# Attention in a two-layer transformer: two copies out of PSUM pass from ScalarE to VectorE, and the outputs' bank is cleared later

## The chip, the cores and the metric

The kernel runs on one core of a Trainium2 chip. The metric is the device time of one execution in microseconds (us); lower is better. The engines are TensorE (PE, with its weight loads as PEld), VectorE (DVE), ScalarE (ACT), GpSimd (POOL) and SyncE (SP, which issues most of the DMAs).

## The reference

Two layers, each of a cross-attention and a gated mixture of experts, on x of 4 x 512 x 256 with a context of 4 x 1601 x 256. The change touches only the attention, which in both layers has 16 heads of 16 columns:

```python
q, k, v = split(norm(x) @ Wq), split(ctx @ Wk), split(ctx @ Wv)    # layer 0 uses one matrix for all three
scores = einsum('bhqd,bhkd->bhqk', q, k) / sqrt(16)
attn = softmax(scores, axis=-1)                                    # over 1601 keys
out = einsum('bhqk,bhkd->bhqd', attn, v)
x = x + out.reshape(4, 512, 256) @ Wo
```

## The kernel before

The work of a layer's attention is cut into 16 units (`NU`), each of one batch row and four heads (`G`). One unit has 512 queries, 1601 keys in 13 tiles of 128 (`KT`; the last holds 65), and so 52 slots (`SLOTS`): slot n = 4t + j is key tile t of head j. A group is here the four slots from (t, 3) to (t + 1, 2). `attend` writes the order of each engine out by hand; engines meet only at semaphores.

- **Scores.** For each slot TensorE writes one score tile (128 keys x 512 queries) into one of three PSUM banks (`score`, line 852), and ScalarE turns it into weights with `Exp` (line 927). TensorE goes on to slot n only when the exponential of slot n - 3 is done.
- **Weighing.** At j = 2 of each tile TensorE multiplies the four weight tiles of the tile before with the values (`weigh`, line 827, eight matmuls) and adds into the outputs' bank `o_ps`. It waits for the last exponential of that tile, which is that of slot (t, 3) of the same group. The first weighing of a unit (slot 6) also waits on `o_free`, that is, until the outputs of the unit before have been copied out of that bank (line 860).
- **Maxima.** The softmax needs the maximum of each query before its unit begins. So TensorE also computes, one unit ahead, the scores with queries as rows, in 26 runs per unit (`max_run`, line 783), into two PSUM double banks (`run`), and VectorE reduces each run (`maximum`, lines 955 and 959). Run k + 2 can't start before maximum k is done (`run_free`). Two runs go out per group, one behind slot (t, 3) and one behind slot (t + 1, 1). A step works on maxima 8 to 25 of the next unit and 0 to 7 of the one behind it; the shorter kind (line 959) takes the last columns of four query blocks.
- **Turned maxima.** When a unit's maxima are whole, GpSimd splits them in two parts, TensorE turns them at slot 40 into a score bank (`turn_max`, line 803), and that bank is copied into `max_rows`, 8 x 512 (line 908). TensorE goes on to slot 42 only when this copy is done (`rows_ready`, line 851). SyncE then sends the rows into the query tile, where the next unit's scores subtract them.
- **Outputs.** When a unit's last weighing is done, its outputs are copied from `o_ps` to `o_sb` (line 914); TensorE turns them behind its sixth run of the next unit (`turn_out`, line 812), which waits for the fifth run's maximum, and VectorE divides by the sums (`normalize`, lines 972 and 974). Run 7 waits for that.

In the kernel before, both copies stand in ScalarE's queue: the one of the outputs behind the exponential of slot 3, the one of the turned maxima behind that of slot 39. `o_ps` is cleared by VectorE once per layer, ahead of all maxima (line 981).

Of the kernel before, what the change touches and what calls it, by code (L numbers as in the profile page):

```python
# [12 lines left out]
B, S, D = 4, 512, 256  # L13
# [6 lines left out]
KT = len(KTILES)  # L20
BANK = 512
KCH = [(k0, min(BANK, NKEY - k0)) for k0 in range(0, NKEY, BANK)]
G = 4
NG = H // G
NU = B * NG
# [14 lines left out]
SHIFT = 2  # L40
# [12 lines left out]
SLOTS = KT * G  # L53
RING = 3
# [29 lines left out]
def xattn_moe_kernel(nc, x, ctx, wq0, wo0, gate_w, w1, b1, w2, b2, w3, b3, sw1, sw2, sw3,  # L84
# [25 lines left out]
    def rows(w):  # L110
        return w.rearrange("(c p) n -> p c n", p=P)
# [15 lines left out]
    with whole:  # L127
# [532 lines left out]
        def attend(l, first, maxima, stored, merged, sorting):  # L660
# [3 lines left out]
            with ExitStack() as st:  # L664
# [22 lines left out]
                LEAD = 8  # L687
                EARLY = 4
                NORM_AT = 6
                TURN_AT = 10  # L690
                assert (LEAD + NORM_AT) % NRS == TURN_SLOT and MAXES % NRS == 0
                TURN = TURN_AT * G
# [5 lines left out]
                def turn_bank(u):  # L698

                    return score[(u * (SLOTS + 1) + TURN) % NS]  # L700
# [3 lines left out]
                with nc.Block() as block:  # L704
# [195 lines left out]

                    @block.scalar
                    def _(act):
                        def rows(v, bank, behind_rows):
                            act.wait_ge(rows_turned, v + 1)

                            if behind_rows:
                                act.wait_ge(shift_in, v * SHIFT * 16)
                            nc.scalar.copy(max_rows[:], bank[0:SHIFT * G, 0:S]).then_inc(rows_ready, 1)

                        def copy_out(u, behind):  # L910
                            act.wait_ge(pv_done, (u + 1) * KT + 3)
                            if behind:
                                act.wait_ge(o_turned, u)
                            nc.scalar.copy(o_sb[:], o_ps[:]).then_inc(o_free, 1)

                        def step(u, r, ahead, behind, second):
                            for t, (k0, kn) in enumerate(KTILES):

                                if t == KT - 1:
                                    act.wait_ge(pv_done, u * KT + 3)  # L920
                                elif t >= 2:
                                    act.wait_ge(pv_done, u * KT + t - 1 + 3)
                                else:
                                    act.wait_ge(pv_done, u * KT + t + 1)
                                for j in range(G):
                                    act.wait_ge(s_ready, u * SLOTS + t * G + j + 1)
                                    nc.scalar.activation(prob[(t % 2 if t < KT - 1 else 2) * G + j][0:kn, :],  # L927
                                                         score_bank(u, t * G + j, ahead)[0:kn, :], ACT.Exp, scale=SCALE
                                                         ).then_inc(exp_done, 1)
                                    if t == TURN_AT - 1 and j == G - 1 and ahead:  # L930
                                        rows(u + 1, turn_bank(u), True)
                                if t == 0 and behind:
                                    copy_out(u - 1, second)

                        act.sem_inc(exp_done, NS)
                        rows(0, score[0], False)
                        for u in range(RING):
                            step(u, u, True, u > 0, u > 1)
                        for i in range(1, LOOPS - 1):
                            for r in range(RING):  # L940
                                step(RING * i + r, r, True, True, True)
                        for u in range(RING * (LOOPS - 1), NU):
                            step(u, u % RING, u + 1 < NU, True, True)
                        copy_out(NU - 1, True)

                    @block.vector
                    def _(dve):
# [30 lines left out]
                        dve.sem_inc(run_free, NRS)  # L978
                        for r in range(RING):
                            dve.sem_inc(att_out[r], 16)  # L980
                        nc.vector.memset(o_ps[:], 0.0).then_inc(o_free, 1)

                        def step(u, r, runs, behind, k, done_before=LEAD):
                            for n in range(max(runs, 1)):
                                if n == min(NORM_AT, runs) and behind:
                                    normalize(u - 1, (r - 1) % RING, k)
                                if n < runs:
                                    ahead, at = divmod(done_before + n, MAXES)
                                    maximum(u + 1 + ahead, (r + 1 + ahead) % RING, at)

                        for n in range(MAXES):
                            maximum(0, 0, n)
                        for n in range(EARLY):
                            maximum(1, 1, n)
                        step(0, 0, MAXES + LEAD - EARLY, False, 0, EARLY)
# [5 lines left out]
                        for u in range(RING * (LOOPS - 1), NU):  # L1001
                            runs = min(MAXES, (NU - 1 - u) * MAXES - LEAD) if u + 1 < NU else 0
                            step(u, u % RING, runs, True, (u - 1) // RING)
                        normalize(NU - 1, (NU - 1) % RING, (NU - 1) // RING)


# [943 lines left out]
```

## Time and profile before

| | us |
|---|---|
| median of 3 runs | 2174.97 |
| lowest and highest run | 2165.87 and 2181.44 |
| the profiled execution's own time | 2167.28 |
| its span on the chip | 2165.5 |

The profiled execution is one execution of the program. Its span runs from the first instruction to the last; the rest of its time lies around it. Busy time counts an engine's instructions, not its waits. A timeline row gives the start, the duration, the engine and line, the operation with the tile it writes and those it reads, the count, and in brackets the idle time before it with what ended it. Rows of the same line that follow one another on an engine are merged, and matmuls overlap, so that one row's end can lie behind the next one's start.

### The profile page before, as it was taken

The page shows a single profiled execution, that of the slowest core. Times are in us where ns is not written, and L with a number is a line of the kernel's source. Part 1 is how long each engine was busy: PE and PEld are TensorE (multiplying, and loading weights), DVE is VectorE, ACT ScalarE, POOL GpSimd, SP SyncE. Part 2 cuts the span into 40 slices and gives each one's busy share as a digit, 9 for nine tenths or more (in the row PEclk, how much of TensorE's full clock was granted, in tenths as well). Part 3 has the DMA queues.
Part 4 walks back from the last instruction along what each step waited for, and adds up shares of the span by engine and source line. Part 5 has one row for each costly group of instructions (what it writes and reads, how often), then busy time and mean ns, then how long its engine had stood idle before and what let it go on. Part 6 is the DMA issues. An engine that isn't in the chain of part 4 may idle for free. (4 is left out here: it accounts for less than half of the span.)

```text
span 2165.5 us, 31711 instructions
## 1 busy us (share of the span) xinstructions
PE 1963.4 (91%) x11732; PEld 1135.6 (52%) x11732; DVE 1476.9 (68%) x2071; ACT 1195.7 (55%) x2299; POOL 272.1 (13%) x298
## 2 busy tenths in 40 slices
PE   6878999999999968879778799999999998699999
PEld 5753333333333356668667433333333334588888
DVE  4677888888888154456456888888888861754444
ACT  3315777777777722244323077777777775333332
POOL 1020000000000003612361200000000000033222
PEclk9877999999999978989889699999999999899999
DMA  5684564453533041153366743535353503000001
GB/s 206 252 218 66 71 151 66 60 68 57 72 53 45 23 127 32 59 194 94 102 248 222 182 64 57 71 55 73 53 75 50 83 4 74 15 15 30 19 12 39
DMA packets 109082, 187.08 MB, mean 86 GB/s; under 512 B 30018, under 2 KB 75754, under 8 KB 108804
## 3 DMA queue, kind: packets, MB, share of 16 engines
q1 hardware_dynamic: 103668, 168.15, 36.6%
q0 software_dynamic: 5264, 16.91, 2.3%
q8 instruction: 96, 1.57, 0.3%
q14 instruction: 54, 0.44, 0.1%
HBM read 114.41 MB, written 70.07 MB: 85 GB/s over the span
## 5 line engine op out<-in xcount | busy, mean ns | idle before, releaser
L927 ACT ACTIVATE a_prob<-a_score 128x512 f32<-128x512 f32 (+1 forms) x1664 | 870.4, 601 | 249.8 <-PE a_score L852 249.3
L955 DVE TENSOR_REDUCE a_part_max<-a_run 128x2 f32<-128x1024 f32 x768 | 906.8, 1221 | 146.8 <-PE a_run L783 146.7
L852 PE MATMUL a_score<-a_qst,a_kst 50*128 50x512 f32 (+1 forms) x1664 | 611.7, 453 | 7.4 <-ACT a_prob L927 3.4
L852 PEld LDWEIGHTS a_score<-a_qst,a_kst 50*128 50x128 f32 (+1 forms) x1664 | 269.3, 183 | 512.5 <-ACT a_prob L927 482.0
L783 PE MATMUL a_run<-a_kst,a_qst 48*128 48x512 f32 (+1 forms) x2048 | 508.3, 416 | 30.4 <-DVE a_part_max L955 22.1
L827 PE MATMUL a_o_ps<-a_prob,a_va 128*17 128x512 f32 (+1 forms) x3328 | 441.8, 603 | 3.0 <-ACT a_prob L927 0.9
L783 PEld LDWEIGHTS a_run<-a_kst,a_qst 48*128 48x128 f32 x2048 | 245.3, 194 | 105.7 <-DVE a_part_max L955 68.3
L720 POOL TENSOR_TENSOR a_max_cols<-a_neg_max,a_zero 128x16 fp32r<-128x16 f32 x32 | 7.1, 222 | 1073.8 <-DVE a_neg_max L965 1073.8
L1847 DVE TENSOR_TENSOR golden_hidden<-golden_sg,golden_ups 128x512 f32<-128x512 f32 x64 | 43.9, 688 | 125.9 <-PE golden_ups L146 84.7
L1798 ACT ACTIVATE golden_sg<-golden_gps 128x512 f32<-128x512 f32 x64 | 38.3, 598 | 147.7 <-PE golden_gps L146 147.6
L827 PEld LDWEIGHTS a_o_ps<-a_prob,a_va 128*17 128x17 f32 (+1 forms) x3328 | 56.0, 95 | 107.9 <-ACT a_prob L927 57.1
L146 PE MATMUL golden_gps<-xnT,golden_wT 128*128 128x512 f32 x384 | 102.4, 402 | 9.9 <-DVE golden_hidden L1847 5.5
L1821 POOL TENSOR_TENSOR golden_hT<-golden_hidden,golden_hT 128x512 fp32r<-128x512 f32 x64 | 82.9, 1296 | 208.6 <-ACT golden_hT L1804 208.6
L146 PE MATMUL golden_ups<-xnT,golden_wT 128*128 128x512 f32 x384 | 100.3, 396 | 0.0
L146 PE MATMUL p_kps<-p_cxT,p_wp 128*128 128x512 f32 (+1 forms) x384 | 84.3, 381 | 16.0 <-DVE p_parts L601 11.4
L146 PEld LDWEIGHTS golden_dps<-golden_wT,golden_hT 128*128 128x128 f32 x768 | 95.4, 188 | 2.9 <-POOL golden_hT L1821 0.2
L146 PE MATMUL golden_dps<-golden_wT,golden_hT 128*128 128x256 f32 x768 | 96.4, 281 | 0.0
L146 PEld LDWEIGHTS p_kps<-p_cxT,p_wp 128*128 128x128 f32 x384 | 69.7, 201 | 32.5 <-issue 18.8
L146 PEld LDWEIGHTS golden_gps<-xnT,golden_wT 128*128 128x128 f32 x384 | 70.8, 190 | 26.5 <-DVE golden_hidden L1847 5.7
L146 PEld LDWEIGHTS golden_ups<-xnT,golden_wT 128*128 128x128 f32 x384 | 72.6, 189 | 17.8
L972 DVE RECIPROCAL a_rsum<-a_run 128x16 f32<-128x16 f32 x32 | 7.9, 248 | 95.1 <-PE a_run L812 95.1
L496 ACT CAST p_cxT<-p_tps 128x512 fp32r<-128x512 f32 (+1 forms) x56 | 30.2, 542 | 76.5 <-PE p_tps L407 76.4
(251 smaller groups left out, 1957.8 us busy)
## 6 DMA issues: line engine op xcount, KB each, us to landing
a_kst<-kparts SPq DMA_DIRECT2D x192, 200.1 KB, 7.2
kparts<-p_parts SPq DMA_DIRECT2D x32, 800.5 KB, 8.9
vals<-p_vst SPq DMA_DIRECT2D x8, 1768.0 KB, 6.0
a_va<-vals SPq DMA_DIRECT2D x32, 442.0 KB, 11.1
a_qst<-qparts SPq DMA_DIRECT2D x192, 64.0 KB, 7.7
cx<-in_ctx SPq DMA_DIRECT2D x6, 1536.0 KB
qparts<-p_parts SPq DMA_DIRECT2D x32, 256.0 KB, 5.6
sorted_in<-so_nothing POOLq DMA_DIRECT2D x1, 5120.0 KB, 18.1
```

What stands on the lines that cost most here:

```text
L146: last = nc.tensor.matmul(dst, lhsT(a, c), rhs(b, c), start=(n == 0), stop=(n == len(terms) - 1))
L496: nc.scalar.copy(cxT[HIGH][:, :, k0:k0 + kn], tps[t2 % 2][:].rearrange("p (c n) -> p c n", c=C)[:, :, 0:kn]).then_inc(t_high, 1)
L720: step.link(nc.gpsimd.tensor_tensor(max_cols[:, :, :, 0, :], by_duo(neg_max), by_duo(zero), ALU.add))
L783: last = nc.tensor.matmul(bank[:, x, at:at + kn], qst[r][rows_, j, t * P:(t + 1) * P], kst[r][rows_, j, k0:k0 + kn], start=True, stop=True)
L827: last = nc.tensor.matmul(o_ps[32 * j:32 * j + VW, :], va[r][0:kn, t, j, :], prob[(t % 2 if t < KT - 1 else 2) * G + j][0:kn, :], start=(t ...
L852: nc.tensor.matmul(bank[0:kn, :], kst[r][at, j // DUO, k0:k0 + kn], qst[r][at, j // DUO, :], start=True, stop=True).then_inc(s_ready, 1)
L927: nc.scalar.activation(prob[(t % 2 if t < KT - 1 else 2) * G + j][0:kn, :], score_bank(u, t * G + j, ahead)[0:kn, :], ACT.Exp, scale=SCALE ...
L955: ins = nc.vector.reduce_max(part_max[r][:, at:at + DUO, a], run[n % NRS][:], AX_X)
L972: step.link(nc.vector.reciprocal(rsum[:], sums[:, :, :, HD]))
L1798: nc.scalar.activation(sg[half][:], gps[half][:], ACT.Silu).then_inc(s_done, 1)
L1821: nc.gpsimd.tensor_tensor(hT[b % 2][LOW][:, half, :], hidden[half][:], plain(hT[b % 2][HIGH][:, half, :]), ALU.subtract).then_inc(h_done, 1)
L1847: nc.vector.tensor_tensor(hidden[half][:], sg[half][:], ups[half][:], ALU.mult).then_inc(p_done, 1)
```

## The change

VectorE takes both copies of units that have a unit before or behind them; only the first turned maxima of a layer are still copied by ScalarE. `copy_out(u - 1)` stands in VectorE's queue ahead of the third maximum of step u (`OUT_AT`), and `rows(u + 1)` ahead of the 21st of 26 (`TURN * 26 // 52` = 20 maxima come before it; in a layer's first unit, with 30 maxima, 23 come before it; in the last but one, with 18, all of them). The outputs' bank is cleared behind the 26 maxima of the layer's first unit. What TensorE, GpSimd and SyncE do and wait for is unchanged.

```diff
+                OUT_AT = 2
...
                     @block.scalar
                     def _(act):
-                        def rows(v, bank, behind_rows):
-                            act.wait_ge(rows_turned, v + 1)
-
-                            if behind_rows:
-                                act.wait_ge(shift_in, v * SHIFT * 16)
-                            nc.scalar.copy(max_rows[:], bank[0:SHIFT * G, 0:S]).then_inc(rows_ready, 1)
-
-                        def copy_out(u, behind):
-                            act.wait_ge(pv_done, (u + 1) * KT + 3)
-                            if behind:
-                                act.wait_ge(o_turned, u)
-                            nc.scalar.copy(o_sb[:], o_ps[:]).then_inc(o_free, 1)
...
-                                    if t == TURN_AT - 1 and j == G - 1 and ahead:
-                                        rows(u + 1, turn_bank(u), True)
-                                if t == 0 and behind:
-                                    copy_out(u - 1, second)
...
+                        act.wait_ge(rows_turned, 1)
+                        nc.scalar.copy(max_rows[:], score[0][0:SHIFT * G, 0:S]).then_inc(rows_ready, 1)
...
                     @block.vector
                     def _(dve):
-                        nc.vector.memset(o_ps[:], 0.0).then_inc(o_free, 1)
+
+                        def rows(v, bank):
+                            dve.wait_ge(rows_turned, v + 1)
+                            dve.wait_ge(shift_in, v * SHIFT * 16)
+                            nc.vector.tensor_copy(max_rows[:], bank[0:SHIFT * G, 0:S]).then_inc(rows_ready, 1)
+
+                        def copy_out(u):
+                            dve.wait_ge(pv_done, (u + 1) * KT + 3)
+                            if u:
+                                dve.wait_ge(o_turned, u)
+                            nc.vector.tensor_copy(o_sb[:], o_ps[:]).then_inc(o_free, 1)
 
                         def step(u, r, runs, behind, k, done_before=LEAD):
-                            for n in range(max(runs, 1)):
+                            for n in range(runs + 1):
+                                if n == min(OUT_AT, runs) and behind:
+                                    copy_out(u - 1)
                                 if n == min(NORM_AT, runs) and behind:
                                     normalize(u - 1, (r - 1) % RING, k)
+                                if runs and n == min(TURN * max(runs, MAXES) // SLOTS, runs):
+                                    rows(u + 1, turn_bank(u))
                                 if n < runs:
                                     ahead, at = divmod(done_before + n, MAXES)
                                     maximum(u + 1 + ahead, (r + 1 + ahead) % RING, at)
 
                         for n in range(MAXES):
                             maximum(0, 0, n)
+                        nc.vector.memset(o_ps[:], 0.0).then_inc(o_free, 1)
                         for n in range(EARLY):
                             maximum(1, 1, n)
...
+                        copy_out(NU - 1)
                         normalize(NU - 1, (NU - 1) % RING, (NU - 1) // RING)
```

## Rows read from the trace of the kernel before

**Rows 1.** Windows: start:end, length, busy us of each engine, clock; layer 1's attention.

```profile
1247.00:1820.00 573.00, 561.68 (x3613) 223.13 (x3616) 452.34 (x432) 448.41 (x863) 6.67 (x30) 1.00 0.40 57
```

**Rows 2.** Timeline, a group in mid-unit: layer 1, unit 4.

```profile
1409.10 0.50 PE L852 MATMUL a_score<-a_qst,a_kst 50*128 50x512 f32 x1
...
1409.63 2.06 ACT L927 ACTIVATE a_prob<-a_score 128x512 f32<-128x512 f32 x4 [0.53 <-PE a_score L852]
...
1409.87 2.36 DVE L955 TENSOR_REDUCE a_part_max<-a_run 128x2 f32<-128x1024 f32 x2 [0.24 <-PE a_run L783]
1410.28 0.49 PE L852 MATMUL a_score<-a_qst,a_kst 50*128 50x512 f32 x1
1410.70 1.05 PE L827 MATMUL a_o_ps<-a_prob,a_va 128*17 128x512 f32 x8
1411.69 0.50 PE L852 MATMUL a_score<-a_qst,a_kst 50*128 50x512 f32 x1
...
1412.28 0.50 PE L783 MATMUL a_run<-a_kst,a_qst 48*128 48x512 f32 x1
```

**Rows 3.** Single tiles: line, operation, count, ns least/median/most, first and last start.

```profile
L914 ACT COPY a_o_sb<-a_o_ps x32: 580/580/585, 223.0 to 1820.8; 128x512 f32<-128x512 f32 x32
...
L981 DVE MEMSET a_o_ps<- x2: 485/485/485, 140.1 to 1210.4; 128x512 f32 x2
...
L908 ACT CAST a_max_rows<-a_score x32: 574/575/577, 171.9 to 1777.3; 8x512 fp32r<-8x512 f32 x32
```

**Rows 4.** VectorE's groups by line and form: count, busy us, mean ns, idle before.

```profile
L955 DVE TENSOR_REDUCE a_part_max<-a_run 128x2 f32<-128x1024 f32 x768 | 906.8, 1221 | 146.8 <-PE a_run L783 146.7
...
L959 DVE TENSOR_REDUCE a_part_max<-a_run 128x8 f32<-128x528 f32 x64 | 45.0, 704 | 15.1 <-PE a_run L783 15.0
...
L591 DVE COPY p_vst<-p_vps 128x256 f32<-128x256 f32 x48 | 18.2, 416 | 6.5 <-PE p_vps L424 6.4
```

**Rows 5.** Timeline, the copy of the outputs and their turning: layer 1, unit 4.

```profile
1393.11 2.36 DVE L955 TENSOR_REDUCE a_part_max<-a_run 128x2 f32<-128x1024 f32 x2 [0.20 <-PE a_run L783]
...
1395.64 2.36 DVE L955 TENSOR_REDUCE a_part_max<-a_run 128x2 f32<-128x1024 f32 x2 [0.17 <-PE a_run L783]
...
1395.89 0.58 ACT L914 COPY a_o_sb<-a_o_ps 128x512 f32<-128x512 f32 x1
...
1396.05 0.49 PE L852 MATMUL a_score<-a_qst,a_kst 50*128 50x512 f32 x1
...
1396.61 1.05 PE L827 MATMUL a_o_ps<-a_prob,a_va 128*17 128x512 f32 x8
...
1398.50 0.71 DVE L959 TENSOR_REDUCE a_part_max<-a_run 128x8 f32<-128x528 f32 x1 [0.51 <-PE a_run L783]
...
1399.36 0.63 PE L812 MATMUL a_run<-ident,a_o_sb 128*128 128x128 f32 x4 [0.35 <-DVE a_part_max L959]
```

**Rows 6.** Timeline, the turned maxima: layer 1, unit 4.

```profile
1420.23 2.43 DVE L955 TENSOR_REDUCE a_part_max<-a_run 128x2 f32<-128x1024 f32 x2 [0.24 <-PE a_run L783]
...
1420.76 0.57 ACT L908 CAST a_max_rows<-a_score 8x512 fp32r<-8x512 f32 x1 [0.16 <-PE a_score L803]
...
1421.48 0.47 PE L852 MATMUL a_score<-a_qst,a_kst 50*128 50x512 f32 x1
...
1423.63 2.36 DVE L955 TENSOR_REDUCE a_part_max<-a_run 128x2 f32<-128x1024 f32 x2 [0.97 <-PE a_run L783]
...
1424.04 0.49 PE L852 MATMUL a_score<-a_qst,a_kst 50*128 50x512 f32 x1
```

**Rows 7.** Timeline, VectorE behind the first 26 maxima of layer 0.

```profile
174.47 5.75 DVE L955 TENSOR_REDUCE a_part_max<-a_run 128x2 f32<-128x1024 f32 x5 [4.35 <-PE a_run L783]
```

**Rows 8.** Timeline and window, TensorE where layer 0's unit 3 begins.

```profile
292.37 0.50 PE L852 MATMUL a_score<-a_qst,a_kst 50*128 50x512 f32 x1 [1.14 <-DMA a_qst<-a_max_rows]
...
294.05 1.91 PE L827 MATMUL a_o_ps<-a_prob,a_va 65*17 65x512 f32 x8
```
```profile
290.00:300.00 10.00, 8.86 (x43) 2.97 (x36) 6.09 (x6) 5.79 (x11) 0.00 (x0) 0.66 1.01 365
```

## The prediction before the run

> **What bounds the kernel now.** The change lies wholly in the two attentions, so I first read the busy times of one of them by window [rows 1]: of 573.00 us TensorE is busy 561.68, VectorE 452.34, ScalarE 448.41, with the granted clock at 1.00, the higher level (2.4 GHz). The two engines between which work is moved are both idle for a fifth of the time and nearly alike. But TensorE's share doesn't mean that it is full, since its rows overlap; I read the order inside a group from the timeline instead.
>
> A group in mid-unit is a closed loop of two engines [rows 2]. Score (t, 3) starts at 1409.10. ScalarE, idle for 0.53 until then, starts its exponential at 1409.63; this takes 0.60 (most of its four together take 2.06). Score (t + 1, 2) follows at 1410.28, the weighing 0.42 behind it at 1410.70, and behind the weighing comes the next score (t, 3), at 1411.69: 2.59 us for the loop. What sets the pace is the latency of score, exponential, score, weighing. ScalarE waits 0.53 in each loop and VectorE 0.24. VectorE is close behind, though: its two maxima end at 1412.23, and the group's second run goes out at 1412.28 [rows 2], as soon as a bank is freed. So neither engine's sum of work counts here, only when a particular instruction is done.
>
> A unit has thirteen such groups and two places where the copies stand. I read both in the timeline.
>
> **The copy's price on VectorE.** The trace has no copy of 512 columns from PSUM on VectorE. Its copy of 256 columns from PSUM takes 416 ns, and the two kinds of reductions from PSUM differ by 1221 - 704 = 517 ns for 496 columns, 1.04 ns a column [rows 4]. So 416 + 256 x 1.04 = 683 ns; I take 0.68. As bounds I take 0.485, the clearing of this very bank, which only writes [rows 3], and 0.70, the reduction of 528 columns [rows 4]. ScalarE needs 0.58 for the outputs and 0.575 for the turned maxima [rows 3], so each copy becomes 0.1 longer.
>
> The Trainium skill (VectorE: DVE Perf Modes, the section on the TRN2 errata) gives 120 cycles plus one a column at 0.96 GHz for a copy out of PSUM, an estimate of 0.66 us, and for ScalarE 172 cycles plus one a column at 1.2 GHz, 0.57, with which our 0.575 agrees; no row here shows the first. With 0.66 the sum below would be some 0.7 us lower. The same skill (Advanced Engine Details and Errata, The Read-Write Bubble) places ScalarE closer to PSUM and VectorE closer to SBUF and advises to use them so; this speaks against the change by the 0.1 of each copy, no more.
>
> **Part 1, the outputs.** Before, ScalarE copies at 1395.89, behind the exponential of slot 3, until 1396.47. Slot 6 goes out at 1396.05 and the first weighing at 1396.61, 0.56 behind it [rows 5], where mid-unit it is 0.42 [rows 2]: the copy holds TensorE for 0.14. Afterwards VectorE copies between two pairs of maxima. The first pair ends at 1395.47 [rows 5], the last weighing of the unit before is over by then, and 0.68 later, at 1396.15 at the latest, the bank is free: ahead of 1396.47, when the weighing could go. The 0.14 is gained.
>
> What is queued behind this copy on VectorE? The second pair of maxima, at 1395.64 before. It starts at 1396.07 at the latest (successive reductions start 0.08 before the recorded end of the one ahead: two take 2.36, not 2.44 [rows 4, 5]) and ends near 1398.4 instead of 1398.00. Then the short maximum: it had waited 0.51 for its run until 1398.50 [rows 5], and with everything 0.14 earlier that run is there at 1398.36. VectorE is free at about the same moment, so the turning of the outputs, which waits for this maximum (1399.36, 0.35 idle [rows 5]), keeps the 0.14. The cover is that idle 0.51; a copy of 0.9 would spend it and give the 0.14 back. The sixth run waits for the second pair: 0.05 is spare.
>
> ScalarE's 0.58 itself buys nothing: its next exponentials wait for TensorE anyway [rows 2]. There are 15 such places in each layer, 30 in all: 30 x 0.14 = 4.2 us less, between 0 and 4.2.
>
> **Part 2, the turned maxima.** Here the copy is on the path now and stays there: the turned bank is full at 1420.76, ScalarE's 0.57 follows, and slot 42 goes out at 1421.48 [rows 6]. On VectorE nothing is in the way: the pair of maxima ahead of the copy is done 0.24 before 1420.23 [rows 6], at 1419.99, so VectorE stands and waits for the turning. From 1420.76 the copy takes 0.68, and slot 42 is 0.11 later.
>
> The new wait has something queued behind it: the two maxima that ran at 1420.23 for 2.43 now start at 1421.36 and end at 1423.72. What waits for them is runs 22 and 23. Run 22 needs the first, done at 1422.6, and goes out behind slot 43, later than that: no loss. Run 23 needs the second and goes out at 1423.78; its two matmuls need 0.23 each (spacing of starts), so that slot 46 follows at 1424.25, where 1424.04 [rows 6] plus the 0.11 would be 1424.15. That is up to another 0.10. VectorE's own delay ends there: it had 0.97 idle before 1423.63 [rows 6]. So 0.11 to 0.21 a unit; I take 0.15, and 30 x 0.15 = 4.5 us more. By the bounds of the copy: at 0.485 slot 42 is 0.09 earlier, 2.7 us less in all; at 0.70, with run 23 charged fully, 30 x 0.23 = 6.9 more. If VectorE's new wait costs a further 0.1 in each unit at a place that I haven't seen, that is 3 more.
>
> **The rest.** In each layer's first unit VectorE is late already and one maximum more stands ahead of the copy: between 0 and 1.22 [rows 4], I take 0.6, twice, 1.2 us. The last outputs of a layer are copied with nothing beside it: 2 x 0.1 = 0.2. The clearing (0.485 [rows 3]) moves into a gap in which VectorE waits 4.35 us for a run [rows 7], and before it ran ahead of the first run, where VectorE also had nothing to do: 0 both ways, and the first weighing that needs it comes later still. SyncE sends the rows 0.1 later, some ten slots ahead of the unit that reads them; nothing there.
>
> **Sum.** -4.2 + 4.5 + 1.2 + 0.2 = +1.7 us on the profiled execution's 2167.28 (span 2165.5), 0.1%. Against the median of the runs, 2174.97, which lies 7.7 above that execution, I forecast 2177, no change that can be measured: runs of this kernel spread over 15.6 us, so that about 1% (22 us) is what a measurement can tell from nothing.
>
> **Rivals.**
> - *VectorE becomes the bound (slower).* VectorE has only 0.24 us of idle time in a group [rows 2], and the second run of a group goes out the moment it frees a bank. If the idle 0.51 and 0.97 [rows 5, 6] aren't there to be used, because TensorE's order moves along with the delay, each unit pays the two copies (1.36) less two groups' slack (0.48): 0.9 x 30 = 27 us, 2202. It decides from the point where the copy and its wait delay a pair of maxima by more than the idle time before the next. For it speaks the second run's start 0.05 behind VectorE's end; against it, that both copies stand right ahead of the unit's two longest gaps. 8%.
> - *ScalarE's time is won (faster).* If exponentials are what the group waits for, taking 0.58 + 0.575 [rows 3] off ScalarE gives up to 1.155 x 30 = 35 us, 2140. Against it: ScalarE waits 0.53 for TensorE in a group [rows 2], so that it has time for each copy. 4%.
> - *The clock falls.* In layer 0's unit 3 TensorE stood 1.14 us for a DMA, and the weighing behind it took 1.91 instead of 1.05, the window's granted clock being 0.66 [rows 8], between the two levels because part of it is at 1.2 GHz. If the new wait let TensorE stand as long in each unit, the stand and two slow weighings (1.14 + 2 x 0.86 = 2.9) would cost 30 x 2.9 = 86 us, 2264. The longest new stand that I find is 0.2. 1%. The Trainium skill (TensorE: Matmul & The Clock Gate, What's actually happening) describes this as a gate with just these two levels, ruled by how busy the engine is, which agrees with these rows.
>
> **How the numbers follow.** 87% for my forecast, 8, 4 and 1% for the rivals. The sum's bounds run from -7 (a copy of 0.485: -4.2 - 2.7) to +10 (a copy of 0.70, part 1 without gain in half the units, the first units charged fully, the unseen 3: 6.9 - 2.1 + 2.4 + 0.2 + 3). With 6 us on either side for the spread of a median, where single runs lie up to 9 from theirs, that is 2162 to 2191, which leaves out the rivals' 13% and a little of my own case. Slower by over 1% is the first and third rival and little of my own case: 0.08. Faster by over 1% is the second: 0.04. The rest, 0.88, is within 1%.
>
> **What would show it.** Slot 6 to the first weighing should fall from 0.56 to 0.42. VectorE's copies should take 0.68 each; slot 42 should follow the turning by 0.11 more than before. VectorE should show a gap before the second copy and lose the 0.97 behind it. The mid-unit group should keep its 2.59, and a unit its length within 0.1. I am wrong if runs wait for maxima in most groups of a unit, or if the weighing of slot 6 now waits for VectorE.

## The result: some 0.3% faster, and most of it comes through the granted clock

The changed kernel takes 2162.76 us (median of 15 runs, 2157.66 to 2172.81) beside 2174.97 (15 runs) for the kernel before on the same chip: a ratio of 0.9951, 95% interval 0.9928 to 0.9973. Two more comparisons, on two other chips, gave 0.9975 [0.9953, 0.9996] and 0.996 [0.9935, 0.9984]. Over all runs with a clock on record, 39 of the changed kernel and 161 of the one before (the 15 of the first comparison have none), the means are 2164.4 and 2171.1, 6.7 us apart. Runs over 1.5% above the fastest of their kernel count as slow and are left out: two of the kernel before, and two of the twelve of outputs_in_quarters below, whose mean clock with them would be 0.9382 instead of 0.9414. I had forecast 2177, no change.

The two profiled executions don't show this: their spans are 2165.0 and 2165.5 us. What they show is that the instructions moved as worked out. VectorE's groups after the change by line and form (count, busy us, mean ns | idle us before):

```profile
L934 DVE TENSOR_REDUCE a_part_max<-a_run 128x2 f32<-128x1024 f32 x768 | 904.3, 1219 | 115.4 <-PE a_run L784 114.0
...
L938 DVE TENSOR_REDUCE a_part_max<-a_run 128x8 f32<-128x528 f32 x64 | 45.0, 704 | 2.5 <-PE a_run L784 1.3
...
L970 DVE COPY a_o_sb<-a_o_ps 128x512 f32<-128x512 f32 x32 | 21.8, 682 | 72.5 <-PE a_o_ps L828 72.5
L964 DVE CAST a_max_rows<-a_score 8x512 fp32r<-8x512 f32 x30 | 20.3, 678 | 26.5 <-PE a_score L804 26.5
```

The copies take 0.682 and 0.678 us where I had 0.68 from [rows 4]. The Trainium skill (VectorE: DVE Perf Modes, the section on the TRN2 errata) would have it at an estimated 0.66; the rows decide for 0.68. Of the idle time ahead of the reductions a part is used up, most plainly ahead of the short one (15.1 in [rows 4], 2.5 here; 146.8 and 115.4 for the long ones).

The copy of the outputs in layer 1's unit 4, the place of [rows 5], in the timeline after:

```profile
1394.85 0.68 DVE L970 COPY a_o_sb<-a_o_ps 128x512 f32<-128x512 f32 x1
...
1395.45 2.35 DVE L934 TENSOR_REDUCE a_part_max<-a_run 128x2 f32<-128x1024 f32 x2
1395.52 0.49 PE L853 MATMUL a_score<-a_qst,a_kst 50*128 50x512 f32 x1
1395.94 1.05 PE L828 MATMUL a_o_ps<-a_prob,a_va 128*17 128x512 f32 x8
...
1397.83 0.71 DVE L938 TENSOR_REDUCE a_part_max<-a_run 128x8 f32<-128x528 f32 x1
...
1398.69 0.63 PE L813 MATMUL a_run<-ident,a_o_sb 128*128 128x128 f32 x4 [0.34 <-DVE a_part_max L938]
```

Slot 6 goes out at 1395.52 and the first weighing at 1395.94, 0.42 behind it instead of 0.56; the idle 0.51 ahead of the short maximum is gone, and the outputs are turned 2.75 behind the first weighing, as before (1399.36 - 1396.61 in [rows 5]). The 0.14 is won and kept.

The turned maxima in the same unit, the place of [rows 6]:

```profile
1419.48 0.60 PE L804 MATMUL a_score<-ident,a_max_cols 128*8 128x128 f32 x4
...
1420.12 0.68 DVE L964 CAST a_max_rows<-a_score 8x512 fp32r<-8x512 f32 x1 [0.76 <-PE a_score L804]
...
1420.72 4.73 DVE L934 TENSOR_REDUCE a_part_max<-a_run 128x2 f32<-128x1024 f32 x4
1420.94 0.47 PE L853 MATMUL a_score<-a_qst,a_kst 50*128 50x512 f32 x1 [0.21 <-DVE a_max_rows L964]
...
1423.51 0.50 PE L853 MATMUL a_score<-a_qst,a_kst 50*128 50x512 f32 x1
```

VectorE stands 0.76 for the turning; slot 42 follows the start of the copy by 0.82 instead of 0.72; then come four maxima without a gap where [rows 6] has 0.97. Slot 46 is 2.57 behind slot 42, as before (2.56): run 23 delays nothing.

I read the length of a group as the time from the exponential of (t, 3) to that of (t + 1, 3). The medians over units 4 to 12 of both layers: the first group of a unit, which holds the first weighing, 2.74 before and 2.59 after; the group with the turned maxima 3.39 and 3.50; all 13 together 35.67 and 35.65. That is all that the order of the instructions changes in mid-layer. Over 30 units it is under 1 us and can't give 6.7.

### The profile page after: what moved, and what is told of

Same layout as the page of the kernel before. It is cut to its first block and busy times, and to the rows that moved or that the text cites. A ratio compares the mean times of both kernels' runs of the same rounds, so it can differ in the third digit from the quotient of the medians.

```text
span 2165.0 us, 31711 instructions
## 1 busy us (share of the span) xinstructions
PE 1965.5 (91%) x11732; PEld 1137.9 (53%) x11732; DVE 1509.6 (70%) x2133; ACT 1164.9 (54%) x2237; POOL 272.1 (13%) x298
## 5 line engine op out<-in xcount | busy, mean ns | idle before, releaser
L934 DVE TENSOR_REDUCE a_part_max<-a_run 128x2 f32<-128x1024 f32 x768 | 904.3, 1219 | 115.4 <-PE a_run L784 114.0
L784 PEld LDWEIGHTS a_run<-a_kst,a_qst 48*128 48x128 f32 x2048 | 240.5, 195 | 112.3 <-DVE a_part_max L934 76.5
L970 DVE COPY a_o_sb<-a_o_ps 128x512 f32<-128x512 f32 x32 | 21.8, 682 | 72.5 <-PE a_o_ps L828 72.5
```

The source lines that it names most:

```text
L784: last = nc.tensor.matmul(bank[:, x, at:at + kn], qst[r][rows_, j, t * P:(t + 1) * P], kst[r][rows_, j, k0:k0 + kn], start=True, stop=True)
L934: ins = nc.vector.reduce_max(part_max[r][:, at:at + DUO, a], run[n % NRS][:], AX_X)
L970: nc.vector.tensor_copy(o_sb[:], o_ps[:]).then_inc(o_free, 1)
```

## The experiments

The numbers of all runs are taken apart in one way. Each run lists its time and its mean granted clock. Within one kernel (345 runs, without the three kernels that fall most), a run whose clock is 0.001 lower takes 1.53 us longer, and this explains 89% of the spread. So a difference between two kernels can be split into one by the clock and one **at one clock**. "±" is a standard error.

| kernel | runs | mean us to before | mean clock | by the clock | at one clock |
|---|---|---|---|---|---|
| before | 161 | 0 | 0.9455 ± 0.0003 | 0 | 0 |
| outputs on VectorE | 36 | -8.9 | 0.9486 ± 0.0007 | -4.8 ± 1.2 | -4.2 ± 0.4 |
| turned maxima on VectorE | 25 | -2.6 | 0.9482 ± 0.0008 | -4.2 ± 1.3 | +1.7 ± 0.5 |
| changed kernel | 39 | -6.7 | 0.9485 ± 0.0004 | -4.7 ± 0.8 | -2.0 ± 0.4 |
| clearing alone | 12 | +3.6 | 0.9437 ± 0.0015 | +2.8 ± 2.3 | +0.9 ± 0.5 |

**The parts alone.** Three kernels take one part of the change each, on one chip with the kernel before run a second time under another name.

```diff
 # outputs_only: ScalarE keeps rows(); VectorE gets copy_out
+                                if n == min(OUT_AT, runs) and behind:
+                                    copy_out(u - 1)
 # rows_only: ScalarE keeps copy_out; VectorE gets rows
+                                if runs and n == min(TURN * max(runs, MAXES) // SLOTS, runs):
+                                    rows(u + 1, turn_bank(u))
 # clear_only: the memset of o_ps moves behind the first 26 maxima, nothing else
```

> The kernel before, unchanged, timed against itself. Theory 'places' (each copy's place in a unit decides: -0.14 us and +0.11 us a unit, some 1 us net over 30 units, and the rest of the measured -10.7 us isn't the copies' work but TensorE's granted clock outside them): the ratio is 1.000 and single runs spread over some 20 us, longer ones at a lower mean granted clock (0.943 to 0.953 over 15 us in the changed kernel's runs). Theory 'chance' (the -0.5% is only how the runs fell): this ratio strays from 1 by 0.3% or more.

> Only the copy of the outputs passes to VectorE; the turned maxima stay on ScalarE, the bank is cleared where it was. 'Places': the group with the copy falls from 2.73 to 2.59 us in every unit, the turned maxima's group stays at 3.39, units 35.53 instead of 35.67, -4.2 us or -0.2%. Rival 'clock' (this copy on ScalarE lets TensorE's clock fall in some executions): -0.5%, with a higher mean granted clock in the runs than the kernel before. 'Chance': anything within 0.4%.

> Only the copy of the turned maxima passes to VectorE. 'Places': the turned maxima's group rises from 3.39 to 3.50 us, units 35.78, +3.3 us or +0.15%. Rival 'clock' (it is this copy that gives the gain): -0.5% with a higher granted clock. Rival 'bound' (VectorE's wait holds the runs): units over 36.3, +20 us or more.

> Only the clearing of the outputs' bank moves behind the first 26 maxima. 'Places': VectorE is idle in both places, 0 us, ratio 1.000. Rival 'clock' (the order at a layer's start decides when the clock rises): -0.3 to -0.5%, with the first unit of a layer shorter (38.1 instead of 39.8 us) and the clock's rise earlier.

Measured: the kernel before against itself 1.001 [0.9988, 1.0033], the outputs 0.9965 [0.9939, 0.999], the turned maxima 0.9986 [0.9961, 1.001], the clearing 1.002 [0.9989, 1.0052]. Most of the gain belongs to the outputs; neither the clearing nor chance gives it. The single parts were run again on another chip, and the outputs beside the changed kernel on a third.

> The changed kernel once more, beside the others on one chip. So far its runs had a mean granted clock of 0.9487 against 0.9456 for the kernel before, and a time 1.59 us longer per 0.001 less clock; at one clock it was 1.8 us faster. Theory 'stand' (the output copy on ScalarE holds TensorE's first weighing of a unit for 0.14 us, and this tips the clock to its lower level in some units of some executions): clock 0.948 to 0.949 again, ratio 0.995 to 0.997. Theory 'chance': clock as before, ratio 0.999.

> The outputs' copy alone on VectorE, once more, as the candidate for the best of all: at one clock it was 4.0 us below the kernel before and some 2 to 3 below the changed one. 'Stand': clock 0.948 again, 0.996 of the kernel before. 'Phase' or 'chance': its clock may be anywhere from 0.944 to 0.950.

> The turned maxima's copy alone on VectorE, once more. It leaves the first weighing's stand as it was, yet its runs had a clock of 0.9489. 'Stand' alone: the clock falls back to 0.9456 within 0.0015 and the time is 2171 to 2176. If this copy raises the clock too, or the unit's length decides: 0.948 to 0.950 again, 2165 to 2168.

> The outputs' copy alone on VectorE, on one chip with the changed kernel. At one clock 2 to 3 us less than the changed one, at a clock 0.0006 lower: 0 to 3 us less in the mean, 2160 to 2163.

> The changed kernel, on one chip with the outputs' copy alone: 2163 to 2165, clock 0.9485, 0.995 to 0.9975 of the kernel before.

Measured: the changed kernel as told above; the outputs alone 0.9965 [0.9934, 0.9996] and 0.9951 [0.9926, 0.9976], the turned maxima alone 0.999 [0.9965, 1.0015]. At one clock the terms are what I worked out for the outputs and less than I took for the turned maxima. But 4.7 of the 6.7 us come with a higher clock, for which the prediction has no term.

**How long TensorE stands at the first weighing.** If the clock depends on that stand of 0.14 us, a longer one must cost far more than its length. Three kernels lengthen it, two with ScalarE's copy and one with VectorE's.

```diff
 # late_copy: from the kernel before, ScalarE's copy one exponential later
-                                if t == 0 and behind:
-                                    copy_out(u - 1, second)
+                                    if t == 1 and j == 0 and behind:
+                                        copy_out(u - 1, second)
 # outputs_in_quarters: from the kernel before, ScalarE's copy in four pieces of 128 columns
+                            for c in range(3):
+                                nc.scalar.copy(o_sb[:, c * P:(c + 1) * P], o_ps[:, c * P:(c + 1) * P])
+                            nc.scalar.copy(o_sb[:, 3 * P:S], o_ps[:, 3 * P:S]).then_inc(o_free, 1)
 # out_at_3: from the changed kernel, VectorE's copy one maximum later
-                OUT_AT = 2
+                OUT_AT = 3
```

> The kernel before with ScalarE's output copy one exponential later, behind slot 4's, so that the first weighing stands some 0.5 us longer. All theories: +0.48 us in 30 units at one clock, +14 us. 'Stand': the clock falls in many more units in the groups behind the copy, mean clock under 0.94, and the time rises by 25 us or more. Rival 'phase' (the odds of a fall move with any small change of a unit's length, either way): the clock stays between 0.944 and 0.950.

> The kernel before with ScalarE's output copy cut into four instructions of 128 columns: the first weighing stands longer than its 0.14 us, but less than the 0.63 of the later copy. 'Stand': the group with the copy at 2.85 to 3.0 us, +4 to 8 us at one clock, and a clock between the two, 0.93 to 0.944, with falls in more units behind the copy: together 2176 to 2200. 'Phase': +4 to 8 us and a clock of 0.944 to 0.950.

> The changed kernel with VectorE's output copy one maximum later (OUT_AT = 3): the copy can't begin before some 1396.8 in the clock of the rows of before, and the first weighing stands about 1.1 us. If the stand matters and not the engine that copies: +1.1 us in 30 units (33 us) and falls of the clock in half of the units or more, mean clock under 0.915, 2240 us or more. If ScalarE's part in the copy is what lets the clock fall: +33 us and a clock of 0.948.

Measured: late_copy 1.0349 [1.0312, 1.0386], outputs_in_quarters 1.0062 [1.003, 1.0095], out_at_3 1.0666 [1.0613, 1.0718]. The late copy in the timeline, layer 1's unit 6, and the granted clock in windows of it (start:end, length, busy us by engine, clock):

```profile
1511.12 0.59 ACT L914 COPY a_o_sb<-a_o_ps 128x512 f32<-128x512 f32 x1
...
1511.86 1.86 PE L827 MATMUL a_o_ps<-a_prob,a_va 128*17 128x512 f32 x8 [0.56 <-ACT a_o_sb L914]
...
1517.85 1.91 PE L827 MATMUL a_o_ps<-a_prob,a_va 128*17 128x512 f32 x8
```
```profile
1505.00:1511.50 6.50, 6.30 (x40) 2.29 (x36) 5.91 (x6) 5.44 (x11) 0.00 (x0) 1.00 0.14 36
1511.50:1520.00 8.50, 8.14 (x36) 3.41 (x38) 3.77 (x6) 3.49 (x7) 0.00 (x0) 0.53 1.06 121
1520.00:1540.00 20.00, 20.00 (x120) 8.44 (x119) 15.92 (x15) 14.52 (x28) 0.45 (x2) 0.86 0.30 49
```

TensorE stands 0.56 for the copy, and the weighing directly behind takes 1.86 instead of 1.05: the clock has gone from 1.00 to the lower of its two levels (1.2 GHz) and stays there for several groups. In units 4, 5, 9 and 10 the same stand is followed by no fall (36.2 us for the unit), in 1 to 3, 6 to 8 and 11 to 13 by one (39.9 to 41.2). VectorE's later copy does it in nearly every unit; here is one in the timeline of out_at_3:

```profile
1394.00 0.68 DVE L970 COPY a_o_sb<-a_o_ps 128x512 f32<-128x512 f32 x1
...
1394.83 1.91 PE L828 MATMUL a_o_ps<-a_prob,a_va 128*17 128x512 f32 x8 [1.05 <-ACT a_prob L915]
```

In order of the first group's length without a fall, the mean clocks are 0.9486 (outputs on VectorE, 2.59 us), 0.9455 (before, 2.74), 0.9414 (in quarters, 2.92), 0.911 (late copy, 3.22); and 0.883 where VectorE's late copy makes TensorE idle for 1.05. So it isn't the engine, it is the stand. The rival "phase", by which any small change of a unit's length moves the clock within 0.944 to 0.950, is out for the two late copies; the quarters alone would not exclude it (0.9414 ± 0.0017). Of the late copy's 75 us, its 0.48 a unit (3.22 - 2.74) explains 14. The Trainium skill (TensorE: Matmul & The Clock Gate, A second HAM failure mode) tells of a kernel whose short, frequent idle times between groups of matmuls let the clock swing between its two levels; these rows agree in that the stands are short, though here there is one in a unit of some 36 us.

**Is it there at 0.14 as well?** The kernel before has that stand, and its profiled execution shows no such fall. Of the seven other traces with that stand, six show falls at first weighings. The clearing alone, layer 0's unit 6, in the timeline, and windows of it:

```profile
403.55 0.58 ACT L914 COPY a_o_sb<-a_o_ps 128x512 f32<-128x512 f32 x1
403.71 0.50 PE L852 MATMUL a_score<-a_qst,a_kst 50*128 50x512 f32 x1
...
404.27 1.86 PE L827 MATMUL a_o_ps<-a_prob,a_va 128*17 128x512 f32 x8
...
410.27 1.91 PE L827 MATMUL a_o_ps<-a_prob,a_va 128*17 128x512 f32 x8
```
```profile
402.00:404.00 2.00, 2.00 (x16) 0.85 (x8) 1.84 (x2) 1.45 (x4) 0.00 (x0) 1.00 0.27 67
404.00:405.00 1.00, 0.93 (x5) 0.16 (x8) 1.00 (x2) 1.00 (x4) 0.00 (x0) 0.69 1.02 152
405.00:406.00 1.00, 1.00 (x8) 0.00 (x0) 0.65 (x1) 0.61 (x2) 0.00 (x0) 0.50 1.05 132
...
414.00:416.00 2.00, 2.00 (x10) 0.15 (x8) 1.72 (x2) 1.03 (x3) 0.00 (x0) 0.50 0.94 109
```

Slot 6 and the first weighing are 0.56 apart, as in [rows 5]; this weighing is at the low clock, and the clock is still at 0.50 ten us later. The unit takes 40.73 us instead of 35.67. Over all traces I counted what each group took beyond the length given above (units 0, 1, 14 and 15, which have other numbers of runs, against lengths of their own, the same for every kernel; a group counts from 0.25 us on):

| mean us per execution, one trace each | layer 0, units 0, 1 | layer 0, unit 3 | other units to 13 | units 14, 15 | layer 1, units 0, 1 | sum |
|---|---|---|---|---|---|---|
| outputs on ScalarE, 8 traces | 6.6 | 4.5 | 3.0 | 1.2 | 3.1 | 18.4 |
| outputs on VectorE, 8 traces | 3.5 | 2.6 | 0.0 | 0.3 | 3.9 | 10.3 |
| of these the changed kernel, 3 | 1.5 | 1.1 | 0.0 | 0.8 | 7.5 | 10.8 |
| and the outputs alone, 3 | 4.4 | 5.1 | 0.0 | 0.0 | 1.8 | 11.4 |

(ScalarE: before, before_again, clear_only, rows_only, rows_again, rows_in_halves, rows_in_thirds, zeros_later. VectorE: the changed kernel and the outputs alone three times each, outputs_and_thirds, outputs_zeros_later.) The falls that begin at a first weighing in the units from 2 on are five of 4.8 to 4.9 us and six of 1.1 to 1.2 us (in unit 15) in the eight traces with ScalarE's copy, 3.9 us an execution, and none in the eight with VectorE's. Set beside the 4.8 ± 1.2 us that the outputs' move gives by the clock over all runs, that is the larger part of it. The stand is not the only place of falls: in the first group of unit 1 they come with either copy (five and four), and in a late group of unit 14 too (two and two). The table's other differences, 3.1 at layer 0's start and 1.9 at unit 3, lie where either kind swings by 6 us and more from trace to trace.

**Does a longer unit raise the clock?** The turned maxima on VectorE seem to raise it too, though the unit is longer. Two kernels lengthen the same place with ScalarE alone, a third does it with the outputs on VectorE.

```diff
 # rows_in_halves (rows_in_thirds: pieces of 172, 172 and 168; outputs_and_thirds: the same with the outputs on VectorE)
-                            nc.scalar.copy(max_rows[:], bank[0:SHIFT * G, 0:S]).then_inc(rows_ready, 1)
+                            nc.scalar.copy(max_rows[:, 0:S // 2], bank[0:SHIFT * G, 0:S // 2])
+                            nc.scalar.copy(max_rows[:, S // 2:S], bank[0:SHIFT * G, S // 2:S]).then_inc(rows_ready, 1)
```

> The kernel before with ScalarE's copy of the turned maxima cut into two instructions of 256 columns: the unit gets longer at the same place as with VectorE's copy, nothing else changes. At one clock some +0.2 us in 30 units, +5 to 6 us. 'Stand': the clock as before, 0.9456 within 0.0015, as the weighing's stand is untouched. 'Phase': the clock rises as it did when only the turned maxima passed to VectorE (0.9489).

> The kernel before with ScalarE's copy of the turned maxima cut into three instructions, so that the unit gets as long (35.78 us) as with this copy on VectorE, on ScalarE. Both: +3 us at one clock. If the unit's length decides how often the clock falls: the clock rises to 0.948 as in the two runs with that copy on VectorE, 2166 to 2169. If ScalarE's release does it: the clock stays at 0.9456, 2172 to 2175.

> The outputs' copy on VectorE and the turned maxima's in three instructions on ScalarE: the unit as long as in the changed kernel (35.64 us), with the one copy on the other engine. If unit length and stand are all that counts: the same time and clock as the changed kernel, 2163 to 2166 and 0.9485. If ScalarE's release counts: 0.001 to 0.003 less clock, 2 to 5 us more.

Measured: 1.0012 [0.9988, 1.0037], 1.0007 [0.998, 1.0033] and 0.9995 [0.9964, 1.0026]. The group with the turned maxima takes 3.44, 3.50 and 3.49 us, so the thirds lengthen it just as VectorE's copy does; their clock is 0.9457 ± 0.0012, that of the kernel before, and at one clock they cost 4.3 ± 0.7. A longer unit by itself doesn't raise the clock. The outputs with the thirds come to -0.5 us, clock 0.9453 ± 0.0012, where -8.9 + 4.3 would be -4.6. This speaks against the stand as the whole account: the first group takes 2.60 us in its trace, so the stand is gone, and yet the clock is 0.0033 ± 0.0014 below that of the outputs alone and no higher than that of the kernel before. Its trace has no fall at a first weighing; most of its excess lies at layer 0's start and at unit 3. For both kernels with thirds the clock came out as the expectations had it for the rival "ScalarE's release": the turned maxima's copy would let the clock fall as long as ScalarE makes it. Against it stands the outputs' copy alone on VectorE, whose clock is 0.9486 with the turned maxima still on ScalarE. With twelve runs each, that rival is neither shown nor excluded.

**The low clock at a layer's start.** TensorE enters each attention at the lower level. This kernel adds to the changed one matmuls whose results nobody reads, among the first maxima.

```diff
+                        def warm(r, pairs):
+                            for _ in range(pairs):
+                                for x in range(DUO):
+                                    rows_ = slice(x * HALF, x * HALF + STACK)
+                                    nc.tensor.matmul(score[2 - x][:], qst[r][rows_, 0, 0:P], kst[r][rows_, 0, 0:BANK],
+                                                     start=True, stop=True)
```

> The changed kernel with matmuls whose results nobody reads, between and behind the 26 first runs of a layer and between the four early ones. If the lower clock at a layer's start is what makes the first unit 38 to 43 us long, in different executions differently: the granted clock of that stretch rises from 0.50, the first unit is 38 or less in both layers, the time falls by 4 to 8 us and the runs spread less. If the first unit's length has another cause: no change, or a few us longer by the added matmuls.

Measured: 1.0004 [0.999, 1.0019] of the kernel before, so the changed kernel's gain is gone. At one clock it is 3.5 ± 0.6 slower than the kernel before, 5.6 slower than the changed one, and its clock, 0.9475 ± 0.0005, is no higher than the changed kernel's 0.9485. It doesn't pay.

**Unit 3 of layer 0.** There the rows' transfer comes late, since GpSimd starts a clearing transfer of 5 MB just ahead of it, and TensorE stands [rows 8]. With the turned maxima on ScalarE that stand was 1.11 us or more in eleven traces, and a low clock followed in ten of them (1.11 to 1.28 us); with them on VectorE it was 1.00 to 1.06 in seven, and a low clock followed directly in one. TensorE where that unit begins, in the timeline after:

```profile
286.95 0.50 PE L853 MATMUL a_score<-a_qst,a_kst 50*128 50x512 f32 x1 [1.04 <-DMA a_qst<-a_max_rows]
...
288.08 1.05 PE L828 MATMUL a_o_ps<-a_prob,a_va 65*17 65x512 f32 x8
```

The stand is 0.10 shorter than in [rows 8], and the weighing takes 1.05 where [rows 8] has 1.91. But the eleventh trace, that of outputs_and_thirds, has the longest stand of all and no fall:

```profile
296.63 0.50 PE L853 MATMUL a_score<-a_qst,a_kst 50*128 50x512 f32 x1 [1.76 <-DMA a_qst<-a_max_rows]
...
297.76 1.05 PE L828 MATMUL a_o_ps<-a_prob,a_va 65*17 65x512 f32 x8
```

So the length of this stand alone doesn't decide whether the clock falls behind it, and the first expectation below, which counts nine traces with a fall in every one, is mistaken there. Two kernels take the stand away.

```diff
 # zeros_later: from the kernel before; outputs_zeros_later: from the outputs alone
                             if sorting and v == RING:
+                                pool.wait_ge(shift_in, (RING + 1) * SHIFT * 16)
                                 sorting.constants(pool)
```

> The kernel before; GpSimd waits until SyncE's transfers of unit 3's turned maxima have landed before it makes the sorting's constants and starts the large clearing transfer, which in the kernel before starts 2.0 us ahead of the sending of these rows and makes TensorE stand 1.1 us where unit 3 of layer 0 begins. In 9 traces with the rows on ScalarE that stand was 1.11 to 1.76 us and a low clock followed in every one; in 7 with the rows on VectorE it was 1.00 to 1.06, and no low clock followed in 6. Theory A (this place is where the rows on VectorE raise the clock): the stand goes, the whole excess of 3.7 to 6.4 us at unit 3 goes with it, 1.1 of it at one clock and about 3 to 5 by the clock: mean granted clock near 0.948, 4 to 6 us faster, ratio near 0.9977. Rival B (the clock rises elsewhere): only the stand itself goes, 1.1 us, ratio 0.9995, clock 0.9453 as before.

> The outputs alone on VectorE, with the same delay of the clearing transfer. Theory A: the two places are apart, so the gains add: 9.2 for the outputs and 4 to 6 for unit 3, 13 to 15 us, ratio near 0.9937, clock near 0.951; faster than both the kernel before and the changed one. Rival B: 9.2 + 1.1 = 10.3 us, ratio 0.9953, clock as with the outputs alone, 0.9486. Rival C (whatever stand is removed, the clock falls at another place as soon as these are gone): clock near 0.9486 and 9 to 10 us, although unit 3 shows no fall.

Measured: 0.9996 [0.997, 1.0022] and 0.9942 [0.9912, 0.9973]. The rows are now sent first and the clearing 4.3 us behind, as SyncE's and GpSimd's rows of zeros_later show:

```profile
290.41 1.28 SPq L738 DMA_DIRECT2D a_qst<-a_max_rows  x2
```
```profile
294.67 1.99 POOL L1071 DMA_DIRECT2D sorted_in<-so_nothing  x1 [0.31 <-POOL so_before L1069]
```

The stand and the fall behind it are gone from both traces (0.4 us are left of unit 3's excess, in another group). Against all runs of the kernel before, zeros_later is 3.1 us faster, of these 1.2 ± 0.8 at one clock, as the stand alone would give, and 1.8 ± 1.8 by the clock: between theory A's 3 to 5 and rival B's 0, and telling neither from the other. With the outputs it is 11.7 us faster than before, 2.7 ± 1.5 more than the outputs alone, between rival B's 10.3 and theory A's 13 to 15; its clock, 0.9497 ± 0.0008, is the highest of all by its mean, but not clear of the 0.9486 ± 0.0007 of the outputs alone. By mean (2159.4 us) it is the fastest kernel that I ran, ahead of the outputs alone (2162.1) and the changed kernel (2164.4); it did not run on one chip with these.

**What this leaves open.** Why the turned maxima alone raise the clock: their two profiled executions have 26.7 and 7.0 us of excess, so single traces can't tell, and unit 3 is a candidate that the last two kernels neither show nor exclude, ScalarE's release another. The two parts' gains by the clock, 4.8 and 4.2, don't add up in the changed kernel's 4.7. Where it falls short shows in the traces, though with three each: the changed kernel has 4 us less than the outputs alone at unit 3 and 5.7 more where layer 1 starts. In the windows there, from its first exponential on, after:

```profile
1240.00:1256.00 16.00, 15.95 (x64) 6.80 (x65) 10.10 (x10) 8.42 (x16) 0.00 (x0) 0.50 0.80 104
1256.00:1272.00 16.00, 15.49 (x95) 5.89 (x91) 13.71 (x12) 11.03 (x22) 0.00 (x0) 0.90 0.00 1
```

and in outputs_again:

```profile
1235.00:1251.00 16.00, 15.16 (x83) 6.50 (x83) 12.84 (x12) 11.18 (x23) 0.00 (x0) 0.82 0.80 104
1251.00:1267.00 16.00, 15.50 (x103) 5.74 (x102) 14.78 (x15) 11.96 (x24) 0.44 (x2) 1.00 0.00 1
```

The changed kernel keeps the low clock for the whole of the first 16 us. What holds it there wasn't tried.

## Why the prediction was wrong, step by step

- **What bounds the kernel.** The loop of score, exponential, score and weighing still takes 2.59 us after the change; neither engine's sum of work mattered. That held.
- **Part 1, the outputs, -4.2 us.** 0.14 a unit in the trace, -4.2 ± 0.4 at one clock. The short maximum's idle 0.51 covered VectorE's delay, as worked out.
- **Part 2, the turned maxima, +4.5 us.** The copy's 0.11 was right, and run 23's up to 0.10 didn't come: slot 46 keeps its 2.57 behind slot 42. So 0.11 x 30 = 3.3 by the trace; +1.7 ± 0.5 at one clock over the runs. This term was mis-sized, by 0.04 a unit in the trace. Why the runs show still less isn't settled.
- **The first units, +1.2 us.** The group with the turned maxima takes 3.65 there instead of 3.40, in both layers: 0.14 beyond the 0.11 of the other units, 0.3 us in all. Mis-sized by 0.9.
- **The clearing** was costed at nothing; alone it measures 0.9 ± 0.5 at one clock and a ratio that holds 1.
- **The sum at one clock** was +1.7 and is -2.0 ± 0.4, inside the bounds of -7 to +10 but of the other sign.
- **VectorE as the bound, and ScalarE's time won**: neither came. Exponentials in mid-unit still wait 0.53 for TensorE (ScalarE in layer 1's unit 4, after), so ScalarE's 30.8 us less work (1195.7 to 1164.9) buy nothing by themselves:

```profile
1411.57 2.06 ACT L915 ACTIVATE a_prob<-a_score 128x512 f32<-128x512 f32 x4 [0.53 <-PE a_score L853]
```

- **The step that failed is the third rival's**: "If the new wait let TensorE stand as long in each unit ... The longest new stand that I find is 0.2. 1%." It looked only for new stands of TensorE, and only for a fall. It took the clock of the kernel before as given, since one profiled execution shows 1.00 from 1247 us to the end of layer 1's attention [rows 1]. The stand of 0.14 that part 1 takes away was priced at its length. The runs show that it costs about as much again through the clock: with the outputs alone on VectorE 4.2 us go at one clock and 4.8 ± 1.2 by the clock, falls come at first weighings from unit 2 on in six of eight traces with ScalarE's copy and in none with VectorE's, and the mean clock sinks as this stand grows, whichever engine makes it. In the changed kernel 4.7 of the 6.7 us come by the clock. How much of these is the stand isn't shown, since the turned maxima alone raise the clock by nearly as much, for a cause that stays open.
- **The sign of it was in the numbers at hand.** The profiled execution lay 7.7 us below the median, and runs spread over 15.6; I took this for the noise that hides a change. The granted clock accounts for 89% of that spread over the runs above, and the change raises it. The row that priced a fall, 1.91 for 1.05 [rows 8], was there too.
- **Two slips of the working.** The third rival's 86 us on 2175, from which the other rivals are reckoned, make 2261, not 2264, and the 0.08 for "slower by over 1%" is less than the 8% and 1% that it is made of.

The predicted range, 2162 to 2191, holds the changed kernel's median by 0.8 us. That is luck: the bounds reach so low for a cheaper copy, which didn't come, and for the spread of a median; the gain through the clock has no part in them.

## What to carry to other kernels

Price a wait of TensorE twice: by its length, and by what a fall of the clock behind it would cost, and do so for the waits that a change takes away, not only for those that it adds. Where an execution lies well above the profiled one, compare the granted clock of the runs before calling the spread noise; a part of a change is measured best at one clock. A copy may move to a slower engine with gain, if there it is done ahead of the one instruction that waits for it.

## What was unexpected of the hardware

- A stand of 0.14 us ahead of one weighing in 35.7 us goes with falls to the lower clock in some units of some executions, each of which costs 1.1 to 4.9 us. Removing it raised the mean clock from 0.9455 to 0.9486; with the turned maxima copied in thirds beside it, the clock stayed at 0.9453.
- Where layer 0's unit 3 begins, stands of 1.11 to 1.28 us were followed by a fall in ten traces, and one of 1.76 us in another trace was not.
- With a stand of 0.56 the falls came in three units, then stayed away for two, and so on through layer 1, though every unit issues the same work.
- ScalarE's copy of 512 columns out of PSUM lost little in pieces: two lengthened the group with the turned maxima by 0.05 us, three by 0.11.
